# An adapter MLP and a gated recurrence on one core: fp32 products in four column tiles, and the output added on VectorE

## The chip, the core and the metric

One NeuronCore of a Trainium2 chip runs the whole program. The metric is device time in microseconds of one execution, in the median over runs. Five engines work side by side, each through its own instruction stream in order: TensorE (PE, matmuls into PSUM banks of 128 partitions x 512 fp32 columns), VectorE (DVE), ScalarE (ACT), GpSimd (POOL) and SyncE (SP, which here only starts DMAs). They wait for one another through semaphores.

## The reference

x is (32 sequences, 256 time steps, 256 features), cond is (32, 256). All is fp32.

```python
# layer 0: MLP with low-rank weights made from cond (rank R = 8)
c = layernorm(cond) * gamma + beta
w = gelu(c @ W1 + bias1) @ W2 + bias2            # -> a1, b1, a2, b2, each (B, 256, 8)
mid = gelu(x @ down + (x @ a2) @ b2.T)
z = x + (x + mid @ up.T + (mid @ b1) @ a1.T)     # x + L0(x), L0(x) = x + out
# layer 1: gated recurrence over the 256 time steps, h starts as cond
gate = sigmoid(h @ Wh.T + z_t @ Wz.T + b)
h = tanh(h * (1 - alpha) + gate * z_t)
y = z + h                                        # the output
```

## The kernel before, in words

Features lie on the partitions in two chunks of 128 (C = 2, the m of an output chunk, the k of a contracted one). The free dimension holds tokens. The 256 time steps are cut into NBLK = 16 blocks of TB = 16 steps; a block is 16 steps x 32 sequences = 512 tokens (TOK), one PSUM bank wide.

**The recurrence** sets the order of everything. One step is: `gate_h` on TensorE (L453: Wh times the last h, added into the `pre_gate` bank, which already holds Wz z + b), two `gate_tanh` on ScalarE (L623), two `scan` on VectorE (L764), two `state_tanh` on ScalarE (L630, which writes `h_all`), then the next `gate_h`. VectorE's `leak_h` (L755) writes the leaking term meanwhile. `gate_h` is four products (m, k) of 128 x 128 by 32 columns, each cut into four matmuls of 32 output rows with `tile_position=(0, 32 j)`: four column tiles of the array. Each fp32 matmul becomes two weight loads and two matmul instructions in the trace, so one step's `gate_h` is 32 matmuls and 32 weight loads.

**The side work** is everything else, cut by hand into pieces that each engine does between the parts of a step: `side_work(s, n)` on TensorE says what is done after `gate_h` of step s of block n. Within block n it makes block n + 1's up projection (`up_base`, `up_adapter`, steps 0 to 5) and its gate input (`gate_z`, steps 6, 7, 14, 15), and block n + 2's down projection (`project_x`, `down_base`, `down_adapter`, steps 6 to 13). Since TensorE works in order, a step's `gate_h` starts only when the side work of the step before is through.

**Precisions.** `down_base` and both adapters are fp32 over the whole array (each product of 512 columns two matmul instructions, L296; an adapter is two products of 256 columns, L334). `up_base` and `gate_z` are three fp32r products instead (hi x hi, lo x hi, hi x lo: parts "hh", "lh", "hl") of weights and data that were split before: `up_hi`, `up_lo`, `wz_hi`, `wz_lo` on VectorE in the run-up (L884, L885), `hid_hi` (L595) and `z_hi` (L602) on ScalarE, `hid_lo` (L743) and `z_lo` (L749) on VectorE, all in pieces of 256 columns. So that the split works, the gate's weights are scaled by a power of two that is found in the run-up (`w_max` to `w_unit_col`, L851 to L873), and `gate_tanh` undoes it through a register. The two projections (L271) and the making of the adapters (L492) are fp32 in four column tiles.

**The output.** z of block n is stored by SP from `z_hi` (L180), then GpSimd's queue adds `z_lo` (L250) and, at the end of the block, `h_all` (L257) to it in DRAM with accumulating DMAs, 512 KB each. Block 0's z goes through `yT`; the last block is added on VectorE (`y_piece`, L736) and stored in three pieces. SP loads a later block's x (L177) once z is made out of the x that lay there, at step 7, and stores `z_hi` right behind.

In the last block (and at some steps of the block before) no side work is left, and `keep_busy` issues three fp32r matmuls of 512 columns a step into an unused bank.

The run-up (to 43 us) loads the weights (the 8 MB of W2 in eight DMAs, the last landing at 26.4 us), makes the adapters, and does blocks 0 and 1's first stages.

Of the kernel before, what the change touches and what calls it, by code (L numbers as in the profile page):

```python
# [6 lines left out]
I32 = mybir.dt.int32  # L7
BF16 = mybir.dt.bfloat16
F32R = mybir.dt.float32r
# [4 lines left out]
P = 128  # L14
EPS = 1e-5


TOP = 2.0 ** 14
SMALLEST = 2.0 ** -40
EXPONENT = 0x7F800000  # L20
UNIT_BITS = float((254 + 14) << 23)

# [4 lines left out]
def build(nc, x, cond, small, Wt, up, down_in, w1_in, W2, b, out):  # L27
# [16 lines left out]
    with ExitStack() as ctx:  # L44
# [6 lines left out]
        def sem(name):  # L51
# [16 lines left out]
        up_hi, up_lo = (sb(f"up_{w}", [P, C, D], F32R) for w in ("hi", "lo"))  # L68
        wz_hi, wz_lo = (sb(f"wz_{w}", [P, C, D], F32R) for w in ("hi", "lo"))
        ones_bf = sb("ones_bf", [P, TOK], BF16)  # L70
        b_rows, b_rest = (sb(f"b_{w}", [P, D]) for w in ("rows", "rest"))
        b_hi, b_mid, b_part = (sb(f"b_{w}", [P, D], BF16) for w in ("hi", "mid", "part"))
        w1 = sb("w1", [P, C, D])
        ones_row = sb("ones_row", [1, P])
        w_max = sb("w_max", [P, 1])
        w_top = sb("w_top", [1, 1])
        w_pow = sb("w_pow", [1, 1])
        w_unit = sb("w_unit", [1, 1])
        w_half = sb("w_half", [1, 1])
        w_unit_col = sb("w_unit_col", [P, 1])  # L80
# [18 lines left out]
        b_col = sb("b_col", [P, C])  # L99
# [9 lines left out]
        hid_hi, hid_lo = (sb(f"hid_{w}", [P, C, TOK], F32R) for w in ("hi", "lo"))  # L109
        z_hi, z_lo = (sb(f"z_{w}", [P, C, TOK], F32R) for w in ("hi", "lo"))  # L110
# [4 lines left out]
        s_cond_in, s_small, s_b, s_w, s_up, s_down, s_w1 = (sem(n) for n in (  # L115
            "cond_landed", "small_landed", "b_landed", "w_landed", "up_landed", "down_landed", "w1_landed"))
        s_w2 = [[sem(f"w2_landed{i}{k}") for k in range(C)] for i in range(4)]
        s_zero, s_parts, s_bias = sem("zeroed"), sem("weight_parts_ready"), sem("bias_parts_ready")
        s_scaled = sem("weight_scaled")
# [10 lines left out]
        s_wmax, s_wmax_row = sem("weight_max_ready"), sem("weight_max_turned")  # L130
        s_unit, s_unit_ps = sem("weight_unit_ready"), sem("weight_unit_spread")
        s_half = sem("gate_scale_ready")

        x_landed = [sem(f"x_landed{p}") for p in range(2)]
        z_stored, z_added = sem("z_stored"), sem("z_added")
        h_added = [sem(f"h_added{p}") for p in range(2)]
        y_stored = sem("y_stored")
# [5 lines left out]
        z_first_made, z_first_stored = sem("z_first_made"), sem("z_first_stored")  # L143
        hid_hi_made, hid_lo_made = sem("hid_hi_made"), sem("hid_lo_made")
        z_hi_made, z_lo_made = sem("z_hi_made"), sem("z_lo_made")
# [13 lines left out]
        FIRST_LO = ((0, 0), (0, 1), (1, 0))  # L159
# [15 lines left out]
        def _(sp):  # L175
# [6 lines left out]
            def store_y(s0, s1):  # L182
                sp.dma_start(out[LAST].rearrange("p (c t) -> p c t", c=C)[:, :, s0 * B:s1 * B],
                             yT[:, :, s0 * B:s1 * B]).then_inc(y_stored, 16)
# [18 lines left out]
            for n in range(NBLK):  # L203
                if n + 2 < NBLK:

                    sp.wait_ge(z_made, 4 * (n + 1))
                    load_x(n + 2)
                if n == 0:
                    sp.wait_ge(z_first_made, 4)
                    store_z(0, yT[:, :, :], z_first_stored)  # L210
                if 1 <= n < LAST:
                    sp.wait_ge(z_hi_made, 4 * n)
                    store_z(n, z_hi[:, :, :].bitcast(F32), z_stored)
            for i, (s0, s1) in enumerate(TAIL):
                sp.wait_ge(y_made, 2 * (i + 1))
                store_y(s0, s1)
            sp.wait_ge(y_stored, 16 * len(TAIL))
            for p in range(2):
                sp.wait_ge(h_added[p], 16 * len([n for n in range(LAST) if n % 2 == p]))
            sp.wait_ge(z_stored, 16 * (LAST - 1))  # L220
            sp.wait_ge(z_first_stored, 16)
            sp.wait_ge(z_added, 16 * (LAST - 1))
# [3 lines left out]
        def _(pool):  # L226
# [15 lines left out]

            for n in range(LAST):

                if n + 1 < LAST:
                    pool.wait_ge(z_lo_made, 4 * (n + 1))
                    pool.wait_ge(z_stored, 16 * (n + 1))
                    pool.dma_start(out[n + 1], z_lo[:, :, :].rearrange("p c t -> p (c t)").bitcast(F32),  # L250
                                   accum_op=ALU.add).then_inc(z_added, 16)
                if n == 0:
                    pool.wait_ge(z_first_stored, 16)
                else:
                    pool.wait_ge(z_added, 16 * n)
                pool.wait_ge(h_made, 2 * TB * (n + 1))
                pool.dma_start(out[n], h_all[:, n % 2, :, :, :].rearrange("p c s b -> p (c s b)"),  # L257
                               accum_op=ALU.add).then_inc(h_added[n % 2], 16)
# [3 lines left out]
        def _(pe):  # L262
# [23 lines left out]
            def project_hid(n, g, bnk=mlp[0]):  # L286
                if g == 0:
                    pe.wait_ge(hid_made, 4 * (n + 1))
                    if bnk is mlp[0]:

                        pe.wait_ge(z_made, 4 * n)
                        pe.wait_ge(hid_hi_made, 4 * (n - 1) + 2)
                project(1, hid, g, v_made, bnk)

            def product(out_cols, weights, src, m, k, start=False, stop=False):
                return pe.matmul(out_cols, weights[:, k, m * P:(m + 1) * P], src, start=start, stop=stop,  # L296
                                 skip_group_check=True)

            def down_base(n, m, k, banks=mlp):
# [6 lines left out]
                product(banks[m][:, :], down, xT[:, n % 2, k, :], m, k, start=(k == 0))  # L306

            def up_base_f32(m, k):
                return product(mlp[m][:, :], upT, hid[:, k, :], m, k, start=(k == 0))


            def parts_product(cols, w_hi, w_lo, src_hi, src_lo, m, k, part, start=False):
                return product(cols, w_lo if part == "lh" else w_hi, src_lo if part == "hl" else src_hi, m, k,
                               start=start)

            def up_base(n, m, k, parts, t0=0, t1=TOK):

                for part in parts:
                    if part == "hh":

                        if k == 0 and m == 1:
                            pe.wait_ge(z_made, 4 * n)
                        if k == 0 and m == 0:
                            pe.wait_ge(v_masked, 2 * (n + 1))
                        pe.wait_ge(hid_hi_made, 4 * (n - 1) + 2 * (max(k, m) + 1))
                    if part == "hl":
                        pe.wait_ge(hid_lo_made, 4 * (n - 1) + 2 * (k + 1))
                    mm = parts_product(mlp[m][:, t0:t1], up_hi, up_lo, hid_hi[:, k, t0:t1], hid_lo[:, k, t0:t1],
                                       m, k, part, start=(k == 0 and part == "hh" and t0 == 0))
                return mm  # L330

            def adapter(rows, bank, src, m, groups):
                for g in groups:
                    mm = pe.matmul(by_batch(bank[:, :])[:, :, g * BG:(g + 1) * BG], rows[:, g, m * P:(m + 1) * P],  # L334
                                   src[:, g, :, :, :].rearrange("p s j b -> p s (j b)"), start=False,
                                   stop=(g == G - 1), skip_group_check=True)
                return mm

            def down_adapter(n, m, groups=(0, 1), banks=mlp):
                pe.wait_ge(u_masked, 2 * (n + 1))  # L340
                adapter(b2T, banks[m], u_sb, m, groups).then_inc(mid_made, 1)

            def up_adapter(n, m, groups=(0, 1)):
                pe.wait_ge(v_masked, 2 * n + groups[-1] + 1)
                return adapter(a1T, mlp[m], v_sb, m, groups)

# [12 lines left out]
            def gate_z(n, m, k, part, t0=0, t1=TOK):  # L359
# [3 lines left out]
                if part == "hh" and k == 1:  # L363
                    pe.wait_ge(bias_set, 4 * n)
# [12 lines left out]
            def side_work(s, n):  # L377
# [14 lines left out]
                if mid and s == 3:  # L392
                    up_adapter(n + 1, 1)
# [559 lines left out]
```

## Time and profile before

| what | value |
|---|---|
| device time, median of 3 runs | 426.28 us (425.16 to 430.03) |
| the profiled execution | 426.87 us, its span 425.1 us, granted clock 0.996 |
| PE busy, matmuls | 407.7 us (96%), 10192 |
| PE weight loads | 261.4 us (61%), 10193 |
| DVE busy | 303.4 us (71%) |
| ACT busy | 250.7 us (59%) |
| POOL busy | 28.0 us (7%) |
| DMA moved | 43.29 MB, mean 102 GB/s |

The span is what the trace covers; the time of the same execution is 1.77 us longer. Busy shares are of the span. A busy PE need not be the limit: ends of matmuls are modelled, and a matmul's duration holds its way through the array. Start to start is the safer reading, and the rows further down are mostly read so.

### The profile page before, as it was taken

Reading aid. Unit: us, or ns where it says so; the run is one execution under the profiler, and the core shown is the slowest. Engines: PE = TensorE matmul, PEld = TensorE weight load, DVE = VectorE, ACT = ScalarE, POOL = GpSimd, SP = SyncE. Lnnn points to the kernel's source line nnn. Section 1 sums busy time; section 2 is a strip of 40 time slices with the busy share of each in tenths; the row PEclk is TensorE's granted clock in tenths of the full one; section 3 lists DMA queues with packets and bytes.
Section 4 is the critical chain, followed back from the end, with each engine's and each line's share of the span. In section 5 each row is a group of like instructions: output and inputs, shape, how many; then the busy total and the mean of one; then the engine's idle time right before and its main releaser. Section 6 shows DMA issues by size and latency. Waiting matters only on the chain.

```text
span 425.1 us, 23417 instructions
## 1 busy us (share of the span) xinstructions
PE 407.7 (96%) x10192; PEld 261.4 (61%) x10193; DVE 303.4 (71%) x1321; ACT 250.7 (59%) x1284; POOL 28.0 (7%) x39
## 2 busy tenths in 40 slices
PE   6989999898989999899999999999999999999997
PEld 3446757556565666657575666667575757666564
DVE  3435777576767677677777777778778777777775
ACT  2123576465656666566566666666666767666443
POOL 2000001010000101000010101010000101010000
PEclk9999999899999999999999999999999999999999
DMA  7970136243363615336363625344453636151021
GB/s 284 422 317 2 53 81 153 49 112 66 102 103 101 103 27 131 52 102 103 103 103 103 96 67 103 55 124 73 109 96 103 103 103 103 55 80 26 12 44 53
DMA packets 11485, 43.29 MB, mean 102 GB/s; under 512 B 1491, under 2 KB 2166, under 8 KB 10358
## 3 DMA queue, kind: packets, MB, share of 16 engines
q0 software_dynamic: 4176, 15.21, 22.7%
q1 hardware_dynamic: 7200, 26.58, 18.7%
q8 instruction: 80, 1.31, 1.3%
q14 instruction: 23, 0.19, 0.1%
q10 hardware_dynamic: 6, 0.00, 0.0%
HBM read 18.19 MB, written 23.59 MB: 98 GB/s over the span
## 4 chain that ended last, share of the span: by engine, by line
PE 89%; DMA 5%; issue 2%; SPq 1%; DVE 1%; ACT 1%; DVEq 0%; ACTq 0%
PE mlp L296 32%; PE pre_gate L453 24%; PE mlp L334 15%; PE pre_gate L296 13%; DMA w<-in_W 5%; PE mlp L271 3%; DVE pre L764 1%; SPq L188 1%; PE pre_gate L334 0%; ACT pre L623 0%; ACT h_all L630 0%; PE pre_gate L492 0%; PE pre L492 0%; SPq L177 0%; PE pre_gate L567 0%
## 5 line engine op out<-in xcount | busy, mean ns | idle before, releaser
L764 DVE TENSOR_TENSOR_SCAN pre<-zp,pre 128x64 f32<-128x64 f32 x512 | 121.8, 283 | 92.0 <-ACT pre L623 91.9
L453 PEld LDWEIGHTS pre_gate<-h_all,wT 128*32 128x32 f32 x8160 | 91.9, 112 | 113.3 <-ACT h_all L630 104.2
L630 ACT ACTIVATE h_all<-pre 128x32 f32<-128x32 f32 x512 | 96.2, 198 | 61.3 <-DVE pre L764 61.0
L453 PE MATMUL pre_gate<-h_all,wT 128*32 128x32 f32 x8160 | 121.2, 200 | 7.5 <-issue 6.6
L623 ACT ACTIVATE pre<-pre_gate 128x32 f32<-128x32 f32 x512 | 69.8, 180 | 68.7 <-PE pre_gate L453 63.8
L755 DVE SCALAR_TENSOR_TENSOR pre<-h_all,leak_col,zp 128x32 f32<-128x32 f32 x510 | 105.6, 252 | 2.8 <-ACT h_all L630 0.2
L296 PE MATMUL mlp<-xT,down 128*128 128x512 f32 x120 | 69.1, 660 | 2.2 <-DMA xT<-in_x 2.2
L296 PE MATMUL mlp<-hid_hi,up_hi 128*128 128x512 f32 (+1 forms) x150 | 51.2, 384 | 0.0
L334 PE MATMUL mlp<-v_sb,a1T 128*128 128x256 f32 x128 | 35.9, 404 | 0.0
L334 PE MATMUL mlp<-u_sb,b2T 128*128 128x256 f32 x120 | 33.7, 404 | 0.0
L250 POOL DMA_DIRECT2D out<-z_lo x14 | 12.0, 859 | 322.0 <-DVE z_lo L749 258.1
L602 ACT ACTIVATE z_hi<-zp 128x256 fp32r<-128x256 f32 x60 | 26.6, 443 | 7.1 <-DVE zp L727 0.2
L296 PE MATMUL mlp<-hid_hi,up_lo 128*128 128x512 f32 (+1 forms) x75 | 28.5, 380 | 1.3 <-issue 1.3
L296 PEld LDWEIGHTS mlp<-hid_hi,up_hi 128*128 128x128 f32 x150 | 26.6, 188 | 5.0
L296 PE MATMUL pre_gate<-z_hi,wz_hi 128*128 128x512 f32 (+2 forms) x75 | 27.3, 430 | 0.2 <-ACT z_hi L602 0.2
L727 DVE SCALAR_TENSOR_TENSOR zp<-xT,mlp 128x256 f32<-128x256 f32 x64 | 26.0, 408 | 1.3 <-PE mlp L334 1.3
L592 ACT ACTIVATE hid<-mlp 128x256 f32<-128x256 f32 x60 | 22.7, 381 | 5.4 <-PE mlp L334 5.4
L743 DVE TENSOR_TENSOR hid_lo<-hid,hid_hi 128x256 fp32r<-128x256 f32 x60 | 24.4, 407 | 1.9 <-ACT hid_hi L595 1.7
L296 PE MATMUL mlp<-hid_lo,up_hi 128*128 128x512 f32 x60 | 25.3, 422 | 0.0
L749 DVE TENSOR_TENSOR z_lo<-zp,z_hi 128x256 fp32r<-128x256 f32 x60 | 24.4, 406 | 0.0
L334 PEld LDWEIGHTS mlp<-v_sb,a1T 128*128 128x128 f32 x128 | 21.8, 189 | 2.9
L616 ACT ACTIVATE pre_gate<-b_col 128x256 f32<-128x256 f32 x60 | 22.9, 381 | 0.0
(115 smaller groups left out, 315.4 us busy)
## 6 DMA issues: line engine op xcount, KB each, us to landing
xT<-in_x SPq DMA_DIRECT2D x16, 512.0 KB, 4.3
w<-in_W SPq DMA_DIRECT2D x8, 1024.0 KB, 15.0
out<-h_all POOLq DMA_DIRECT2D x15, 512.0 KB, 5.6
out<-z_hi SPq DMA_DIRECT2D x14, 512.0 KB, 5.2
out<-z_lo POOLq DMA_DIRECT2D x14, 512.0 KB, 5.3
wT<-in_Wt SPq DMA_DIRECT2D x1, 512.0 KB, 10.0
out<-yT SPq DMA_DIRECT2D x1, 512.0 KB, 2.9
down<-in_down SPq DMA_DIRECT2D x1, 256.0 KB, 3.0
```

The lines of the kernel that those rows point to most:

```text
L296: return pe.matmul(out_cols, weights[:, k, m * P:(m + 1) * P], src, start=start, stop=stop, skip_group_check=True)
L334: mm = pe.matmul(by_batch(bank[:, :])[:, :, g * BG:(g + 1) * BG], rows[:, g, m * P:(m + 1) * P], src[:, g, :, :, :].rearrange("p s j b -> ...
L453: mm = pe.matmul(pre_gate[n % 2][m][rows, s * B:(s + 1) * B], wT[:, k, m * P + j * P // NQ:m * P + (j + 1) * P // NQ], h_all[:, before, k, ...
L602: act.activation(z_hi[:, m, half_of(half)], zp[:, n % 2, m, half * SH:(half + 1) * SH, :, 1].rearrange("p s b -> p (s b)"), ACT.Copy).then ...
L616: act.activation(pre_gate[n % 2][m][:, half_of(half)], b_col[:, m:m + 1].broadcast_to([P, HALF]), ACT.Copy).then_inc(bias_set, 1)
L623: act.activation(gl[c][:, :, 0], pre_gate[n % 2][c][:, s * B:(s + 1) * B], ACT.Tanh, scale=gate_scale).then_inc(gate_out, 1)
L630: act.activation(h_all[:, n % 2, c, s, :], pre[c][:, :, 1], ACT.Tanh, scale=0.5).then_inc(h_made, 1)
L727: dve.scalar_tensor_tensor(zp[:, n % 2, m, half * SH:(half + 1) * SH, :, 1].rearrange("p s b -> p (s b)"), xT[:, n % 2, m, half_of(half)], ...
L743: dve.tensor_tensor(hid_lo[:, m, half_of(half)], hid[:, m, half_of(half)], hid_hi[:, m, half_of(half)].bitcast(F32), ALU.subtract).then_in ...
L749: dve.tensor_tensor(z_lo[:, m, half_of(half)], zp[:, n % 2, m, half * SH:(half + 1) * SH, :, 1].rearrange("p s b -> p (s b)"), z_hi[:, m, ...
L755: dve.scalar_tensor_tensor(gl[c][:, :, 1], state, leak_col[:, c:c + 1], zp[:, n % 2, c, s, :, 1], ALU.mult, ALU.add).then_inc(gate_ready[c ...
L764: dve.tensor_tensor_scan(pre[c].rearrange("p b j -> p (b j)"), zp[:, n % 2, c, s, :, :].rearrange("p b j -> p (b j)"), gl[c].rearrange("p ...
```

## The change

All matmuls of the loop become fp32 in four column tiles, by a helper `in_tiles` that cuts a product of 128 output rows into four of 32, as `gate_h` and the projections were already. The run-up's large products stay whole (`how=whole`). The fp32r parts and all that made them are gone: the splits on ScalarE and VectorE, the scale of the gate's weights and the search for it, the bias as a bf16 matmul (`first_bias` is a VectorE copy now). The side work of TensorE is cut anew in units of U = 32 columns. The output is no longer added in DRAM: VectorE adds y = z + h for every block in four pieces of 256 columns (two at steps 10 and 11, two at steps 2 and 3 of the next block), and SP stores each half block (256 KB, in pieces of 1 KB) once. SP's order is: store the first half of y (step 11), load the next x right behind, store the second half (step 3 of the next block). GpSimd's queue has no DMAs any more. `keep_busy` becomes one product of 256 columns in four tiles.

The core of the diff (run-up bookkeeping and declarations left out):

```diff
-            def store_z(n, part, stored):
-                sp.dma_start(out[n], part.rearrange("p c t -> p (c t)")).then_inc(stored, 16)
...
+            def store_y(n, s0, s1):
+                sp.dma_start(out[n].rearrange("p (c t) -> p c t", c=C)[:, :, s0 * B:s1 * B],
+                             yT[:, :, s0 * B:s1 * B]).then_inc(y_stored[0 if s0 == 0 else 1], 16)
...
+            load_next_x(0)
+            for n in range(LAST):
+                sp.wait_ge(y_made, 4 * n + 2)
+                store_y(n, 0, SH)
+                if n + 3 < NBLK:
+                    load_next_x(n + 1)
+                sp.wait_ge(y_made, 4 * n + 4)
+                store_y(n, SH, TB)
...
-            for n in range(LAST):
-
-                if n + 1 < LAST:
-                    pool.wait_ge(z_lo_made, 4 * (n + 1))
-                    pool.wait_ge(z_stored, 16 * (n + 1))
-                    pool.dma_start(out[n + 1], z_lo[:, :, :].rearrange("p c t -> p (c t)").bitcast(F32),
-                                   accum_op=ALU.add).then_inc(z_added, 16)
...
-                pool.dma_start(out[n], h_all[:, n % 2, :, :, :].rearrange("p c s b -> p (c s b)"),
-                               accum_op=ALU.add).then_inc(h_added[n % 2], 16)
...
+            def in_tiles(out_cols, weights, src, start=False, stop=False):
+
+                for j in range(NQ):
+                    rows = slice(j * P // NQ, (j + 1) * P // NQ)
+                    mm = pe.matmul(out_cols[rows], weights[:, rows], src, start=start, stop=stop,
+                                   skip_group_check=True, tile_position=(0, j * P // NQ))
+                return mm
...
             def keep_busy():
-                for _ in range(3):
-                    product(mlp[1][:, :], up_hi, hid_hi[:, 0, :], 0, 0, start=True, stop=True)
+                in_tiles(mlp[1][:, 0:HALF], down[:, 0, 0:P], xT[:, 0, 0, 0:HALF], start=True, stop=True)
+            U = TOK // 16
             def side_work(s, n):
...
-                    up_base(n + 1, 1, 0, ("hh",), 0, PIECE)
+                    up_base(n + 1, 1, 0, 0, 8 * U)
                 if mid and s == 1:
...
+                    up_base(n + 1, 1, 0, 8 * U, TOK)
+                    up_base(n + 1, 1, 1, 0, 10 * U)
                 if mid and s == 2:
...
+                    up_base(n + 1, 1, 1, 10 * U, TOK)
+                    up_base(n + 1, 0, 0, 0, 12 * U)
                 if mid and s == 3:
                     up_adapter(n + 1, 1)
+                    up_base(n + 1, 0, 0, 12 * U, 14 * U)
                 if mid and s == 4:
...
+                    up_base(n + 1, 0, 0, 14 * U, TOK)
+                    up_base(n + 1, 0, 1)
                 if mid and s == 5:
-                    up_adapter(n + 1, 0).then_inc(mlp_made, 1)
+                    up_adapter(n + 1, 0)
+                    pe.wait_ge(bias_set, 4 * (n + 1))
+                    gate_z(n + 1, 0, 1, 0, U)
...
+                    gate_z(n + 1, 0, 1, U, 9 * U)
                 if mid and s == 7:
...
+                    gate_z(n + 1, 0, 1, 9 * U, TOK)
+                    gate_z(n + 1, 1, 1, 0, 11 * U)
...
+                if mid and s in (8, 9, 10, 11, 12):
+                    gate_z(n + 1, 1, 1, (s + 3) * U, (s + 4) * U)
...
+                if mid and s == 14:
+                    gate_z(n + 1, 0, 0)
                 if mid and s == 15:
-                    gate_z(n + 1, 0, 0, "hl")
-                    gate_z(n + 1, 1, 0, "hl")
+                    gate_z(n + 1, 1, 0)
...
 # ScalarE, side work of a step
-                if mid and s in (4, 5):
-                    z_hi_piece(n + 1, 1, s - 4)
-                if mid and s in (6, 7):
-                    z_hi_piece(n + 1, 0, s - 6)
...
 # VectorE, side work of a step
-                if mid and s in (2, 3) and (n > 0 or (1, s - 2) not in FIRST_LO):
-                    hid_lo_piece(n + 1, 1, s - 2)
+                if n > 0 and s in (2, 3):
+                    y_piece(n - 1, s - 2, SH, TB)
...
-                if mid and s in (10, 11):
-                    z_lo_piece(n + 1, 1, s - 10)
-                if mid and s in (12, 13):
-                    z_lo_piece(n + 1, 0, s - 12)
-                if front and s in (14, 15):
-                    hid_lo_piece(n + 2, 0, s - 14)
+                if n < LAST and s in (10, 11):
+                    y_piece(n, s - 10, 0, SH)
```

## Rows read from the trace of the kernel before

**Rows 1.** The page, chain that ended last, shares of the span by line.
```profile
PE mlp L296 32%; PE pre_gate L453 24%; PE mlp L334 15%; PE pre_gate L296 13%; DMA w<-in_W 5%; PE mlp L271 3%; DVE pre L764 1%; SPq L188 1%; PE pre_gate L334 0%; ACT pre L623 0%; ACT h_all L630 0%; PE pre_gate L492 0%; PE pre L492 0%; SPq L177 0%; PE pre_gate L567 0%
```

**Rows 2.** The timeline, first and last `gate_h`, 254 steps apart.
```profile
44.97 0.46 PE L453 MATMUL pre_gate<-h_all,wT 128*32 128x32 f32 x32
...
420.87 0.47 PE L453 MATMUL pre_gate<-h_all,wT 128*32 128x32 f32 x32
```

**Rows 3.** The chain in order of time, block 6: start us, us, what.
```profile
205.66 0.39 PE pre_gate L453 x32
206.05 1.06 PE mlp L296 x2
...
211.62 0.40 issue
```

**Rows 4.** The timeline, two steps of block 6: start us, us, engine line, out<-in xcount.
```profile
201.44 0.46 PE L453 MATMUL pre_gate<-h_all,wT 128*32 128x32 f32 x32
...
201.72 0.67 PE L271 MATMUL mlp<-xT,adapt 128*32 128x64 f32 x32
...
202.32 0.44 PE L296 MATMUL pre_gate<-z_hi,wz_hi 128*128 128x384 f32 x1
...
205.59 0.46 PE L453 MATMUL pre_gate<-h_all,wT 128*32 128x32 f32 x32
...
205.98 1.13 PE L296 MATMUL mlp<-xT,down 128*128 128x512 f32 x2
...
207.04 0.46 PE L453 MATMUL pre_gate<-h_all,wT 128*32 128x32 f32 x32
```

**Rows 5.** The timeline, a step of the last block.
```profile
405.18 0.48 PE L453 MATMUL pre_gate<-h_all,wT 128*32 128x32 f32 x32
...
405.59 0.97 PE L296 MATMUL mlp<-hid_hi,up_hi 128*128 128x512 f32 x3
...
406.48 0.48 PE L453 MATMUL pre_gate<-h_all,wT 128*32 128x32 f32 x32
```

**Rows 6.** The timeline, making an adapter: two products of 512 columns in tiles.
```profile
14.86 1.92 PE L492 MATMUL pre_gate<-w,hidT 128*32 128x512 f32 x16
...
16.71 1.12 PE L296 MATMUL pre_gate<-xT,down 128*128 128x512 f32 x2
```

**Rows 7.** Groups by line: count, busy us, mean ns, idle before it.
```profile
L764 DVE TENSOR_TENSOR_SCAN pre<-zp,pre 128x64 f32<-128x64 f32 x512 | 121.8, 283 | 92.0 <-ACT pre L623 91.9
...
L749 DVE TENSOR_TENSOR z_lo<-zp,z_hi 128x256 fp32r<-128x256 f32 x60 | 24.4, 406 | 0.0
```

**Rows 8.** The page, DMA queues: packets, MB, share of 16 engines.
```profile
q8 instruction: 80, 1.31, 1.3%
```

**Rows 9.** DMA from 209.6 to 213.6 us: busy tenths in 40 slices, then queue 8.
```profile
DMA  1060000000000000000000000000000000060000
...
q8 instruction: 2, 0.03, 3.2%
```

**Rows 10.** DMA busy tenths in 40 slices, 204 to 210 us.
```profile
DMA  0000000090989500039366899999999998631040
```

**Rows 11.** DMA busy tenths in 40 slices, 43 to 47 us.
```profile
DMA  0000000009143959935749899797422000050000
```

**Rows 12.** The chain in order of time, block 1.
```profile
75.66 1.89 issue
```

**Rows 13.** Busy by engine in three stretches; the column before the last two: PEclk.
```profile
78.00:80.00 2.00, 2.00 (x64) 1.59 (x67) 1.40 (x7) 1.24 (x7) 0.00 (x0) 0.70 0.05 14
80.00:82.00 2.00, 2.00 (x51) 1.44 (x44) 1.05 (x7) 1.10 (x5) 0.00 (x0) 0.50 0.00 0
82.00:84.00 2.00, 2.00 (x38) 1.08 (x37) 1.37 (x8) 1.23 (x6) 0.00 (x0) 0.95 0.44 55
```

**Rows 14.** The chain at the end of the run-up.
```profile
38.82 0.38 PE pre_gate L349
39.20 0.81 PE pre_gate L567 x8
```

More of the change, by code:

```diff
@@ L305, in down_base @@
                         pe.wait_ge(u_masked, 2 * (n + 1))
[L306 to L329, printed above, removed]
-                return mm
@@ L332, in adapter @@
[L332 to L339, printed above, removed]
-                pe.wait_ge(u_masked, 2 * (n + 1))
-                adapter(b2T, banks[m], u_sb, m, groups).then_inc(mid_made, 1)
@@ L359, in gate_z @@
-            def gate_z(n, m, k, part, t0=0, t1=TOK):
-                made = z_lo_made if part == "hl" else z_hi_made
-                if part == "hh" and k == 1:
-                    pe.wait_ge(bias_set, 4 * n)
-                pe.wait_ge(made, 4 * (n - 1) + 2 * (2 - k))
-                parts_product(pre_gate[n % 2][m][:, t0:t1], wz_hi, wz_lo, z_hi[:, k, t0:t1], z_lo[:, k, t0:t1],
-                              m, k, part)
+                how(banks[m][:, :], down[:, k, m * P:(m + 1) * P], xT[:, n % 2, k, :], start=(k == 0))
@@ new lines, in up_base, with adapter @@
+            def up_base(n, m, k, t0=0, t1=TOK, how=in_tiles):
+                if n > 0 and k == 0 and t0 == 0:
+                    if m == 1:
+                        pe.wait_ge(z_made, 4 * n)
+                        pe.wait_ge(hid_made, 4 * (n + 1))
+                    else:
+                        pe.wait_ge(v_masked, 2 * (n + 1))
+                return how(mlp[m][:, t0:t1], upT[:, k, m * P:(m + 1) * P], hid[:, k, t0:t1],
+                           start=(k == 0 and t0 == 0))
+            def adapter(rows, bank, src, m, groups, how=in_tiles):
+                for g in groups:
+                    mm = how(by_batch(bank[:, :])[:, :, g * BG:(g + 1) * BG], rows[:, g, m * P:(m + 1) * P],
+                             src[:, g, :, :, :].rearrange("p s j b -> p s (j b)"), stop=(g == G - 1))
+                return mm
@@ L449, in gate_h @@
                 def gate_h(m, k, stop=False):
-                    for j in range(NQ):
-                        rows = slice(j * P // NQ, (j + 1) * P // NQ)
-                        mm = pe.matmul(pre_gate[n % 2][m][rows, s * B:(s + 1) * B],
-                                       wT[:, k, m * P + j * P // NQ:m * P + (j + 1) * P // NQ],
-                                       h_all[:, before, k, last, :], start=False, stop=stop, skip_group_check=True,
-                                       tile_position=(0, j * P // NQ))
-                    return mm
+                    return in_tiles(pre_gate[n % 2][m][:, s * B:(s + 1) * B], wT[:, k, m * P:(m + 1) * P],
+                                    h_all[:, before, k, last, :], stop=stop)
                 pe.wait_ge(h_made, 2 * (t - 1) + 1)
@@ L705, in _ @@
                     gate_tanh(n, s)
-                    if s == TB - 1 and n + 1 < NBLK:
-                        wait(act, h_added[(n + 1) % 2], 16 * ((n + 1) // 2))
                     early_side_work(s, n)
```

307 lines of the change are left out of this document (71 added, 236 removed).

## The prediction, made before the change ran

> **What bounds the kernel now.** I read four views in this order. The chain of waits by line [rows 1] is matmuls almost everywhere: side work (L296, L334) and `gate_h` (L453). The loop's first and last `gate_h` lie 375.9 us apart [rows 2], 254 steps, so 1.480 us a step; 45.0 us lie ahead of the first and 4.3 behind the last. In order of time, a step is then 0.39 of `gate_h` and 1.06 of side work [rows 3]. The timeline reads the same start to start [rows 4]: 0.39 from `gate_h` to a whole-array product, 1.06 from there to the next `gate_h`, together 1.45. In the last block [rows 5] three shorter products are the side work, and the step is 1.30, the same over the whole block: there TensorE has time left and the step is the round trip ScalarE, VectorE, ScalarE, TensorE. I take 1.305 as the recurrence's floor. So TensorE's side work costs 0.15 us in an ordinary step. What must be seen besides: `gate_h` to a *tiled* product is 0.28 (201.44 to 201.72, [rows 4]), to a whole one 0.39. Passing between the two ways costs 0.11 on entering, and it is paid at both ends of a step.
>
> **TensorE, per product.** Two products of 128 x 128 by 512 columns in four tiles took 1.85 from their start to the next whole one [rows 6]. Less the 0.11 of passing over that is 0.87 each, no slower than a whole fp32 product (1.06 with both passages). A unit of 32 columns is a sixteenth, 0.054. `up_base` and `gate_z` lose their three fp32r parts and get four times as many instructions. After the change a block holds 16 products of 16 units (4 up, 4 gate, 4 down, 4 adapter) = 13.9, two projections of 0.49 (0.60 in [rows 4] less the passage) = 1.0, and 16 `gate_h` of 0.28 = 4.5: 19.4 us, 1.21 a step. The fullest steps hold 18 units, 0.97 + 0.28 = 1.25. All of it is below 1.305, so by column time alone every step falls to the floor. Bounds for a tiled product: 0.87, and 0.93 if nothing of the 1.85 was passage; with 0.93 the fullest step is 1.33, a block about 0.2 longer.
>
> **Instructions, the term that decides.** Queue 8 brought 80 packets of 1.31 MB in all [rows 8], 16 KB each; with 20,385 matmul and weight-load instructions (table) that is 255 a packet, so these are TensorE's code. Packets start at 209.8 and 213.1 [rows 9]. Between them TensorE stands still with the reason "issue" until 212.02 [rows 3]: the code that began to arrive at 209.8 was usable 2.2 later, and the next packet began 1.1 after TensorE had moved into it. I read this as one packet in advance, asked for on entering the one before: 256 instructions can't take less than about 3.3 us. Before the change a block has 1024 instructions of `gate_h`, 128 of projections and 104 others, 1256, or 4.9 packets in some 23.3 us: 4.75 each, slack of 1.4. After it: 1024 + 128 + 31 calls of `in_tiles` at 16, 1648, or 6.44 packets. At the floor a block is 20.9 us, 3.25 a packet: no slack at all. With 3.35 a block is 21.6.
>
> On top come transfers in the way. With x and z_hi (1 MB) issued from 204.3 the engines are busy from 205.3 to 209.6 [rows 10], and the code packet starts only behind them; the price in that block was the 0.40 of [rows 3], in block 1 it was 1.89 [rows 12]. After the change the accumulating DMAs, half of the traffic, are gone; left are 256 KB of y and 512 KB of x behind one another at step 11, and 256 KB at step 3. x alone keeps the engines busy for 2.2 us [rows 11]. One request in six meets that window, with a delay between 0 and about 3; queued matmuls cover part. I take 0.5 a block (bounds 0 and 1.7): 22.1 us a block, 1.381 a step.
>
> **Edits that cost nothing.** VectorE: four z_lo and four hid_lo pieces go, four y pieces of the same shape come (0.41 each, [rows 7]); scan has 92 us of idle time ahead of it, and no step gets a second piece, so the recurrence covers them. The pieces wait for h of steps already made, and for a store of a block ago; nothing is queued behind them that could be late. ScalarE loses eight pieces a block, which were under the round trip; `h_added`, for which it waited at step 15, was long there. SP: the x load stands behind the wait for y's first half now and goes from step 7 to 11; it is needed at step 6 of the next block, 14 us later, against 2.2 us of transfer [rows 11]. If that cover were gone, PE would wait for x. Behind SP's second wait (step 3) stands only a store. POOL's queue is empty. `keep_busy` shrinks to 0.43 us; the last block stays at 1.305 and 80 instructions a step. Clock: TensorE's granted clock stood at full speed through idle parts like those of the last block, so I charge nothing; a bound is one block at half speed in `gate_h` only, 0.2 x 16 = 3 us.
>
> **Run-up.** It hangs on the W2 loads and then on TensorE; the scaling chain lies beside it. Out of the chain go the bias matmul, 0.38, and of the 0.81 of eight small whole products [rows 14] about 0.5, as 32 tiled ones cost like `gate_h`: start 0.9 earlier (bounds 0, where the VectorE bias copies turn late, and 1.5).
>
> **Sum.** 239 steps at 1.381 = 330.1; 15 of the last block at 1.305 = 19.6; 349.7 against 375.9: -26.2. Run-up -0.9. The profiled execution of 426.9 would be 399.8; it lies 0.6 above the median of the runs, 426.3, so 399.2 against that.
>
> **Rivals.**
> *Code keeps up.* Matmuls queued ahead could absorb a packet's delay. For it: the later blocks show few issue stalls. Against it: 3.25 of demand against 3.3. All steps at 1.305: 331.5 in the loop, -44.4 - 0.9: 381. The Trainium skill, "Runtime: NRT & Kernel Launch", section "Instruction fetch mechanics", says that crossing a 16 KiB boundary is mostly hidden; by that rule this rival holds. The 1.89 us of [rows 12] speak against that rule here.
> *Transfers hit every block fully.* 21.6 + 1.7 = 23.3 a block: 348.0 + 19.6, -8.3 - 0.9: 417.
> *Slower: stalls long enough to drop the clock.* After the 1.89 us stall the granted clock went to half, and the three stretches of 2 us [rows 13] have 0.70, 0.50 and 0.95: 1.7 us of full-speed work lost, TensorE being busy throughout. If each block's y and x transfers make such a stall, a block is 21.6 + 1.9 + 1.7 = 25.2: 376.4 + 19.6 = 396.0, +20.1 - 0.9: 445. A stall of 0.40 left the clock alone, one of 1.89 did not; somewhere between them this begins to decide.
> *The tiles lose.* If `gate_h` keeps its 0.39 among tiles and each of a step's two pieces costs 0.05 extra, a step is 0.39 + 0.97 + 0.10 = 1.46, no change: 423. Against it: 0.28 and 1.85 above.
>
> **Chances.** Forecast 0.45, code keeps up 0.20, full transfers 0.15, slower 0.08, tiles lose 0.06; the rest, 0.06, is spread on both sides of no change. The range 381 to 418 takes in the first three, whose ends it is made of. One per cent (422 to 430.5) is what a measurement can tell from no change. Faster: 0.45 + 0.20 + 0.15 and some of the rest, 0.84. Same: 0.08. Slower: 0.08.
>
> **What would show it.** In the profile after: `gate_h` to side work 0.28 in every step; steps of 1.31 between stalls; about 105 packets on queue 8, in the loop rarely under 3.3 us apart; "issue" at TensorE worth some 15 to 20 us, most of it behind step 11; VectorE idle ahead of scan on ScalarE. The forecast is wrong if quiet stretches have packets closer than 3.3 us (then 381), or if steps without an issue stall are over 1.33 (then tiles cost more than rows 6 say), or if the granted clock falls in many blocks.

## The result

The changed kernel takes 433.57 us (median of 4 runs, 430.38 to 435.66) where the kernel before, run beside it, takes 427.34 (425.16 to 430.03): ratio 1.0154, 95% interval 1.0106 to 1.0201. It is slower by 1.5%, a small difference, but one whose interval excludes no change. Forecast were 399.0 us and a range of 381 to 418. The profiled execution took 432.01 us, its span 430.3, at a mean granted clock of 1.000.

The page of the changed kernel: span, busy times, TensorE's granted clock in 40 slices, queues, and the chain that ended last by engine.

```profile
span 430.3 us, 29242 instructions
PE 380.4 (88%) x13292; PEld 221.0 (51%) x13292; DVE 285.6 (66%) x1239; ACT 208.1 (48%) x1160; POOL 3.0 (1%) x10
...
PEclk9999999999999999999999999999999999999999
...
q8 instruction: 104, 1.70, 1.7%
...
PE 81%; issue 9%; DMA 4%; ACT 2%; DVE 2%; SPq 1%; DVEq 0%
```

TensorE is busy for 27 us less than before, its clock was not lowered, and yet the end comes later. Two lines carry the reason: queue 8 brings 104 packets of code instead of the 80 of [rows 8], and "issue" holds 9% of the chain, where it held 2% before. The waits say who stands still for it (for whom, in total, times, longest).

```profile
PEld pre_gate L242 <- issue: 68.3, 167, 1.7
...
PE pre_gate L242 <- issue: 26.5, 42, 1.4
```

The first and last `gate_h`, which answer to [rows 2]:

```profile
43.77 0.44 PE L242 MATMUL pre_gate<-h_all,wT 128*32 128x32 f32 x30
...
425.90 0.51 PE L242 MATMUL pre_gate<-h_all,wT 128*32 128x32 f32 x32 [0.36 <-ACT h_all L505]
```

The 254 steps take 382.1 us, 1.504 each, against 375.9 before and 349.7 in the sum. The loop missed by 32.4 us, which is nearly the whole miss of the total (433.6 less 399.0 is 34.6). Now the same stretch of block 6 as in [rows 4], in the timeline (start, length, then what):

```profile
203.81 0.51 PE L242 MATMUL pre_gate<-h_all,wT 128*32 128x32 f32 x32
204.13 1.04 PE L242 MATMUL mlp<-xT,down 128*32 128x512 f32 x8
204.99 0.25 PE L242 MATMUL pre_gate<-zp,wT 128*32 128x32 f32 x8
205.11 0.51 PE L242 MATMUL pre_gate<-h_all,wT 128*32 128x32 f32 x32
...
206.42 0.51 PE L242 MATMUL pre_gate<-h_all,wT 128*32 128x32 f32 x32
...
212.40 0.44 PE L242 MATMUL pre_gate<-h_all,wT 128*32 128x32 f32 x23
214.27 0.28 PE L242 MATMUL pre_gate<-h_all,wT 128*32 128x32 f32 x9 [1.43 <-issue]
```

The first three `gate_h` start 1.30 and 1.31 apart, with 17 units of side work in each step: the steps themselves are what was forecast. Then one `gate_h` gets 23 of its 32 matmuls out and stands still for 1.43 us in the middle, for want of the other nine. That is no wait for data or for a bank: in the kernel's source the last sixteen of the 32 have one wait (for the second half of h) ahead of the first of them, and none after it.

Where such pauses stand says what they are. Count TensorE's records in order of their start (weight loads, matmuls and what its sequencer does). From 46 to 405 us there are 74 gaps of 0.5 us or more between one record and the next, and 50 of them stand at one and the same place of every 256 records; no other place has more than one. 256 is the number of instructions in a packet of queue 8.

How fast code comes is read in a stretch in which nothing else moves. The chain in order of time (start, length, what):

```profile
228.33 0.46 issue
228.79 0.47 PE pre_gate L242 x34
...
231.81 0.98 issue
232.79 0.28 PE pre_gate L242 x10
```

and the DMA's busy tenths in 40 slices from 229 to 233 and from 233 to 237 us, each with its queue 8:

```profile
DMA  0000000009000000000000000000000000000000
...
q8 instruction: 1, 0.02, 2.3%
```

```profile
DMA  0000000080000000000000079999998279931544
...
q8 instruction: 1, 0.02, 2.1%
```

TensorE moves on at 228.79; the next packet starts 1.1 us later, at 229.9, on an idle DMA; the code is usable at 232.79, 2.9 after that; the packet behind it starts at 233.8, again about 1.0 after TensorE moved on. One turn (from TensorE's move into one packet of code to its move into the next) takes 4.0 us here, and no other transfer was in its way. From 60 to 380 us the DMA view's line of queue 8 counts the turns:

```profile
q8 instruction: 85, 1.39, 1.8%
```

320 / 85 = 3.76 us a packet. Taking each packet's record by itself (93 in the loop, 72 of them with TensorE standing still for it) gives on average 1.31 from TensorE's move to the packet's start, 1.09 of transfer and 1.39 from its landing to the first matmul out of it: 3.79. Some turns are long because x and y are being moved: between 60 and 380 us six packets start over 4.5 us after the one before. The others are 3.67 apart in the mean.

### The profile page after: what moved, and what is told of

Read it like the earlier page. It is cut to its first block, busy times and chain, and to the rows that moved or that the text cites. A ratio compares the mean times of both kernels' runs of the same rounds, so it can differ in the third digit from the quotient of the medians.

```text
span 430.3 us, 29242 instructions
## 1 busy us (share of the span) xinstructions
PE 380.4 (88%) x13292; PEld 221.0 (51%) x13292; DVE 285.6 (66%) x1239; ACT 208.1 (48%) x1160; POOL 3.0 (1%) x10
## 4 chain that ended last, share of the span: by engine, by line
PE 81%; issue 9%; DMA 4%; ACT 2%; DVE 2%; SPq 1%; DVEq 0%
PE pre_gate L242 38%; PE mlp L242 37%; DMA w<-in_W 4%; PE mlp L215 4%; DVE pre L603 2%; PE mlp L248 1%; ACT h_all L505 1%; ACT pre L498 1%; SPq L151 1%; PE pre_gate L400 0%; PE pre_gate L248 0%; SPq L143 0%; DVE u_sb L569 0%; DVE adapt L664 0%; SPq L162 0%
## 5 line engine op out<-in xcount | busy, mean ns | idle before, releaser
L242 PE MATMUL pre_gate<-h_all,wT 128*32 128x32 f32 x8160 | 142.0, 200 | 30.6 <-issue 22.6
L242 PE MATMUL pre_gate<-zp,wT 128*32 128x32 f32 (+3 forms) x1384 | 94.8, 333 | 4.0 <-issue 3.9
L242 PE MATMUL mlp<-xT,down 128*32 128x512 f32 (+1 forms) x624 | 74.9, 535 | 0.7 <-issue 0.6
L242 PE MATMUL mlp<-hid,upT 128*32 128x256 f32 (+4 forms) x960 | 70.0, 381 | 2.1 <-issue 2.0
L242 PEld LDWEIGHTS pre_gate<-zp,wT 128*32 128x32 f32 x1384 | 44.5, 110 | 46.3 <-issue 39.6
L242 PE MATMUL mlp<-v_sb,a1T 128*32 128x256 f32 x512 | 36.3, 381 | 0.6 <-issue 0.5
L242 PEld LDWEIGHTS mlp<-hid,upT 128*32 128x32 f32 x960 | 26.8, 110 | 8.4 <-issue 4.1
L242 PE MATMUL mlp<-u_sb,b2T 128*32 128x256 f32 x448 | 30.3, 381 | 0.0
L587 DVE TENSOR_TENSOR yT<-zp,h_all 128x256 f32<-128x256 f32 (+2 forms) x66 | 26.2, 399 | 0.2 <-ACT h_all L505 0.2
L491 ACT ACTIVATE pre_gate<-small_sb 128x256 f32<-128x256 f32 x60 | 22.9, 382 | 0.0
```

Source lines behind the costliest of these rows:

```text
L242: mm = pe.matmul(out_cols[rows], weights[:, rows], src, start=start, stop=stop, skip_group_check=True, tile_position=(0, j * P // NQ))
L491: act.activation(pre_gate[n % 2][m][:, half_of(half)], cols[:, 4, m:m + 1].broadcast_to([P, HALF]), ACT.Copy).then_inc(bias_set, 1)
L587: dve.tensor_tensor(yT[:, c, s0 * B:s1 * B], zp[:, n % 2, c, s0:s1, :, 1].rearrange("p s b -> p (s b)"), h_all[:, n % 2, c, s0:s1, :].rear ...
```

## The experiments

Three theories stood. A: code comes at one packet of 256 instructions per turn of some 3.8 us, and the loop needs 6.44 packets a block. B: the tiled matmuls' columns are slower beside the rest than the run-up showed. C: transfers of x and y delay the code. The kernel before was timed anew beside each group of runs: medians 425.44 (e1 to e4), 427.24 (e5 to e8), 425.84 (e9, e10). Ratios are to those.

### e1: half the columns in the side work, as many instructions

```diff
             def in_tiles(out_cols, weights, src, start=False, stop=False):
+                if cut[0]:        # set around side_work
+                    w = out_cols.shape[1] // 2
+                    out_cols, src = out_cols[:, :w], src[:, :w]
```

> The changed kernel, with every tiled product of the loop's side work on the first half of its columns only (half of up, gate_z, down and adapter products is left out); gate_h, the projections and the number of instructions stay. Theory A (TensorE's code arrives at one packet of 256 instructions per some 3.8 us and that is the bound): no change, 430 to 435 us, issue stalls as before, 104 packets. Theory B (the tiled columns themselves take too long): the side work loses 7 us a block, so every step falls to 1.305 and the time to about 383. Theory C (the x and y transfers in the way of code): as A.

Measured: 438.75 us, 1.0286 (1.0233 to 1.0340). Two steps of it in the timeline, 2 of the 56 stops that its waits list:

```profile
200.41 0.51 PE L247 MATMUL pre_gate<-h_all,wT 128*32 128x32 f32 x32 [0.26 <-ACT h_all L512]
...
201.71 0.45 PE L247 MATMUL pre_gate<-h_all,wT 128*32 128x32 f32 x24 [0.30 <-ACT h_all L512]
202.87 0.27 PE L247 MATMUL pre_gate<-h_all,wT 128*32 128x32 f32 x8 [0.71 <-issue]
...
205.13 0.44 PE L247 MATMUL pre_gate<-h_all,wT 128*32 128x32 f32 x23
206.80 0.28 PE L247 MATMUL pre_gate<-h_all,wT 128*32 128x32 f32 x9 [1.23 <-issue]
```

```profile
PE pre_gate L247 <- issue: 41.6, 56, 2.1
```

Half of the columns gone, and nothing is gained: B falls. TensorE now waits for h as well (200.41 to 201.71, a step of 1.30 with 0.26 of idleness: the recurrence's floor), and what it saves in columns it spends waiting for code. That it is 5 us slower than the changed kernel I did not expect. The profiled execution is the longest of the four (445.54 us). In it the mean granted clock is 0.958, and the last slices stand at half speed, where the halved `keep_busy` leaves TensorE idle for longer:

```profile
PEclk9989999899999899999999999999989999998955
```

The half speed at the end costs little: the last block's steps are 1.38 instead of 1.31, 1.1 us in all. Another 2.5 us of this execution lie ahead of the loop (first `gate_h` at 46.31). Where the rest comes from stays open.

### e2: two tiles of 64 rows everywhere, half the instructions

```diff
-                for j in range(NQ):
-                    rows = slice(j * P // NQ, (j + 1) * P // NQ)
+                for j in range(2):
+                    rows = slice(j * P // 2, (j + 1) * P // 2)
```

> The changed kernel with in_tiles cutting a product into two column tiles of 64 output rows instead of four of 32, gate_h included: same columns, the instructions of a block fall from 1648 to 888 (3.5 packets). Theory A: the code keeps up, issue stalls in the loop under 5 us, steps at 1.31 to 1.36, the time 382 to 395. Theory B (tiles cost by columns or by passing between them): the same columns at half the number in parallel, so 430 or slower. Theory C: stalls only at the x loads, about 20 us under the changed kernel.

Measured: 420.55 us, 0.9889 (0.9852 to 0.9926), 56 packets, and no wait of a matmul for issue in its list. With half of the instructions the stops for code are gone, and without a change of what is computed the time falls by 13 us. It doesn't fall to the floor that A named, and the timeline says why:

```profile
200.22 0.64 PE L242 MATMUL pre_gate<-h_all,wT 128*64 128x32 f32 x16
200.69 1.05 PE L242 MATMUL mlp<-xT,down 128*64 128x512 f32 x4
...
201.66 0.64 PE L242 MATMUL pre_gate<-h_all,wT 128*64 128x32 f32 x16
...
203.11 0.64 PE L242 MATMUL pre_gate<-h_all,wT 128*64 128x32 f32 x16
```

`gate_h` to the side work is 0.47 here and 0.32 in four tiles (203.81 to 204.13 above), and the step is 1.44. So A's number for e2 missed by a term of its own: a short product is dearer in two tiles than in four. It lengthens the recurrence's round trip too. In the last block, where TensorE waits for h, a step is 1.38 or 1.39 instead of 1.31:

```profile
409.52 0.66 PE L242 MATMUL pre_gate<-h_all,wT 128*64 128x32 f32 x16 [0.26 <-ACT h_all L505]
...
410.90 0.66 PE L242 MATMUL pre_gate<-h_all,wT 128*64 128x32 f32 x16 [0.26 <-ACT h_all L505]
```

### e3: the changed kernel with 128 instructions more a block, the same columns

```diff
+                if split[0]:      # once in every second step
+                    split[0] = False
+                    w = out_cols.shape[1] // 2
+                    in_tiles(out_cols[:, :w], weights, src[:, :w], start, False)
+                    return in_tiles(out_cols[:, w:], weights, src[:, w:], False, stop)
```

> The changed kernel with one side product of every even step cut in two by columns: the same columns and the same result, 16 instructions more in 8 steps of a block, 128 a block, half a packet. Theory A: half a packet at 3.8 us is 1.9 us a block, 28 us in all: 455 to 465. Theory B and C: no change but for a fixed cost of eight small matmuls, at most 0.1 us in steps that have it free: 431 to 438.

Measured: 464.42 us, 1.0877 (1.0814 to 1.0940): 31 us above the changed kernel, for 1,920 instructions, 7.5 packets at 3.8 (28.5). From 60 to 380 us queue 8 has

```profile
q8 instruction: 84, 1.38, 1.9%
```

84 packets, as in e1 (83) and in the changed kernel (85). Three kernels, with half or all of the side work's columns and times from 434 to 464 us, use up code at one rate, 3.8 to 3.9 us a packet. That is A's claim in its plainest form. The chain says where the added time went:

```profile
PE 76%; issue 14%; DMA 4%; DVE 2%; ACT 2%; SPq 1%; DVEq 0%
```

14.0% of 463.8 us against 8.7% of 430.3: 27 us more of "issue". Neither B nor C has a term for that.

### e4: gate_h in four tiles, all side products whole

```diff
-            def adapter(rows, bank, src, m, groups, how=in_tiles):
+            def adapter(rows, bank, src, m, groups, how=whole):
...          (the same in up_base, down_base, down_adapter, gate_z)
```

> The changed kernel with all side products whole (128 x 128) in fp32, only gate_h and the projections in tiles: 1276 instructions a block, 5 packets. Theory A: 5 x 3.8 = 19 us is no bound, issue stalls fall to those of the kernel before (about 10 us); steps are 0.39 + 1.06 to 1.17, 1.45 to 1.56, so 425 to 436, about the time of both kernels, for another reason. Theory B: with the tiles gone and the same passages as before, also 425 to 436, so only the stalls in the trace tell the two apart here.

Measured: 442.92 us, 1.0404 (1.0372 to 1.0437); 81 packets, and again no matmul waits for issue. The number came out 7 us above A's. Three `gate_h` of it:

```profile
200.48 0.46 PE L242 MATMUL pre_gate<-h_all,wT 128*32 128x32 f32 x32
...
202.15 0.46 PE L242 MATMUL pre_gate<-h_all,wT 128*32 128x32 f32 x32
...
203.74 0.46 PE L242 MATMUL pre_gate<-h_all,wT 128*32 128x32 f32 x32
```

Steps of 1.59 to 1.67, TensorE busy for 97% of the span. Fewer instructions, but longer steps. I put that down to the passage between the ways at both ends of each step, and to the many small cuts of the new plan (a single unit of 32 columns, for one) in whole products; how it divides between the two was not tried. Between stalls the tiled steps (1.30) are the shorter ones; what they lack is code in time.

### e5: gate_h in four tiles, the side work in two

```diff
                 for s in range(TB):
+                    parts[0] = NQ
                     step(n, s)
+                    parts[0] = 2
                     side_work(s, n)
```

> The changed kernel with gate_h in four tiles of 32 as it is, and the side products in two tiles of 64: 1400 instructions a block, 5.5 packets. In two tiles everywhere gate_h to side work had become 0.43 instead of 0.29 and that bounded the step at 1.44. If passing between four and two tiles costs nothing: 5.5 x 3.8 = 20.8 us a block, about the floor of 20.9, 383 to 395 us. If it costs what passing to whole products does (0.11 on entering and some 0.1 on leaving): steps of 1.45 and 420 to 430.

Measured: 427.69 us, 1.0019 (0.9989 to 1.0050).

```profile
201.23 0.46 PE L244 MATMUL pre_gate<-h_all,wT 128*32 128x32 f32 x32
201.62 1.08 PE L244 MATMUL mlp<-xT,down 128*64 128x512 f32 x4
202.52 0.26 PE L244 MATMUL pre_gate<-zp,wT 128*64 128x32 f32 x4
202.71 0.46 PE L244 MATMUL pre_gate<-h_all,wT 128*32 128x32 f32 x32
```

The stalls are all but gone (89 packets; one wait of `pre_gate` for issue, 0.3 us), and the step is 1.48: `gate_h` to the side work is 0.39 again, as to a whole product in [rows 4]. On entering the side work, passing from four tiles to two costs what passing to the whole array does.

### e6: the changed kernel without the loads of x in the loop

```diff
                 store_y(n, 0, SH)
-                if n + 3 < NBLK:
-                    load_next_x(n + 1)
```

> The changed kernel without the loads of x inside the loop (blocks 2 to 15 read the x of blocks 0 and 1, so the output is another); y is still stored. Theory A with transfers as a small term: in the changed kernel one request a block waits some 1.5 to 1.9 us longer for its packet to start; without it 14 blocks lose that, less what was covered: 15 to 25 us faster than the changed kernel, 408 to 418, with packets still 3.4 to 3.9 us apart and most steps stalled as before. Theory C (transfers are the whole bound): issue stalls vanish, 385 to 390. If transfers don't matter: 433.

Measured: 431.69 us, 1.0103 (1.0064 to 1.0142), about 2 us below the changed kernel; its loop is 381.1 us against 382.1. Queue 8 has 85 packets from 60 to 380 us, as with the loads. C falls as the main cause, and my own number for this run (408 to 418) with it. How much the x loads cost is less clear than the 2 us look. The two kernels' runs overlap (430.58 to 434.13 here, 430.38 to 435.66 there). Of the six packets that start over 4.5 us after the one before, one is left; but the others are 3.75 us apart in the mean here, against 3.67, and no run shows why. The y stores were not taken out.

### e7: the changed kernel with its pieces cut less finely

```diff
-                    up_base(n + 1, 1, 1, 0, 10 * U)
+                    up_base(n + 1, 1, 1)
...
-                    up_base(n + 1, 1, 1, 10 * U, TOK)
-                    up_base(n + 1, 0, 0, 0, 12 * U)
+                    up_base(n + 1, 0, 0)
...
-                if mid and s in (8, 9, 10, 11, 12):
-                    gate_z(n + 1, 1, 1, (s + 3) * U, (s + 4) * U)
```

> The changed kernel with its own columns and tiles but fewer cuts: up and gate_z in 10 calls a block instead of 19 (steps 1 and 7 carry 24 units of 32 columns, all others 16 or less), 1504 instructions instead of 1648, 5.9 packets instead of 6.4. Theory A: 0.56 packets x 3.8 = 2.1 us a block less, up to 0.5 given back by the two long steps: 405 to 412 us. Theory B (columns or the balance of the steps count): two steps a block 0.27 longer, 8 us more than the changed kernel: 440.

Measured: 418.68 us, 0.9750 (0.9678 to 0.9823), 95 packets. 144 instructions a block fewer, the same products and columns, and 15 us less: this is e3 the other way round. The size was missed: expected were 405 to 412. Of the profiled execution (420.21 us, the longest of the four) 3.4 us lie ahead of the loop: its first `gate_h` starts at 47.22 instead of 43.77, after a stretch (20 to 34 us) with a granted clock of 0.80 and 0.64. The rest is in the loop. By the mean turn I had counted with 5.9 packets a block for 1,504 instructions; but 39 packets of 89 in its loop still stop TensorE, and the stops still hold 5% of the chain:

```profile
PE pre_gate L242 <- issue: 12.7, 16, 1.7
```

My reading, which no run tests by itself: demand isn't even. Steps of many short pieces need code faster than a turn gives it, and what a slack step leaves over isn't kept, as no trace here shows TensorE with more than one packet in advance.

### e8: the kernel before, without the accumulating DMAs

```diff
-                    pool.dma_start(out[n + 1], z_lo[:, :, :]..., accum_op=ALU.add)
...
-                pool.dma_start(out[n], h_all[:, n % 2, :, :, :]..., accum_op=ALU.add)
```

(with the waits of VectorE, ScalarE and SP for them)

> The kernel before, without its accumulating DMAs (z_lo and h are not added to the output, and nothing waits for them): the output part of the change by itself, as far as it can be had. Theory A: its instruction packets (4.9 a block) have 1.0 us of slack and stall only behind transfers, 7.9 us in the loop; with half of the traffic gone most of that goes: 417 to 422 us. If accumulating DMAs cost nothing here: 425.

Measured: 418.13 us, 0.9777 (0.9727 to 0.9826), inside what was expected. "issue" falls from 2.3% of the chain between 60 and 380 us to 0.4%, and one wait is left:

```profile
PE pre_gate L439 <- issue: 1.1, 1, 1.1
```

Over the whole loop, 9.2 us shorter here, "issue" falls from 2.3% of 376 us to 0.5% of 367, which is 6.8 us. In the trace of the kernel before, five stalls of more than 1 us stand in the chain, at 75.66, 97.65, 122.17, 147.01 and 171.39, and at each of them the accumulating DMAs' queue was moving data just ahead of the code packet. So the kernel before did lose to transfers, 9 us, most of it to GpSimd's by way of code. The change takes them out, and that part of it is a gain. All the rest of the change, laid on a kernel that without them stands at 418, costs 15 us. The stall of 0.40 in [rows 3] was of the other kind: the packet stood behind x and z_hi, which SP moves, and the one wait left in e8 (at 178.10) comes 6 us after such a pair was issued.

### e9: e7, with the adapters' products whole

```diff
-            def adapter(rows, bank, src, m, groups, how=in_tiles):
+            def adapter(rows, bank, src, m, groups, how=whole):
...
-            def down_adapter(n, m, banks=mlp, how=in_tiles):
+            def down_adapter(n, m, banks=mlp, how=whole):
```

> The kernel with fewer cuts, and in addition the four adapter products of a block whole (8 instructions each instead of 32): 1408 instructions a block, 5.5 packets. Theory A: 5.5 x 3.8 = 20.8 us is under what the steps need, 10 tiled steps at 1.305, 4 whole ones at 1.45 and two long ones at 1.57 = 22.0 us a block: 395 to 405 us, against 418.7 with fewer cuts alone, and under 10 us of issue stalls. If what helped with fewer cuts was something else than the count of instructions (fewer short products), the four passages a block only cost: 425.

Measured: 409.02 us, 0.9584 (0.9517 to 0.9651): 4.2% faster than the kernel before, 24 us below the changed one. 90 packets, and the waits for issue are

```profile
PE pre_gate L242 <- issue: 3.1, 6, 0.8
```

A block has 1,408 instructions here, 5.5 packets, 20.9 us at 3.79: just what a block takes at the floor. Its timeline shows what keeps it off the floor, and why the forecast was 4 us short:

```profile
203.25 0.51 PE L242 MATMUL pre_gate<-h_all,wT 128*32 128x32 f32 x32
...
204.56 0.51 PE L242 MATMUL pre_gate<-h_all,wT 128*32 128x32 f32 x32
204.88 1.48 PE L242 MATMUL mlp<-hid,upT 128*32 128x256 f32 x16
206.18 0.45 PE L242 MATMUL pre_gate<-h_all,wT 128*32 128x32 f32 x30
...
207.42 0.51 PE L242 MATMUL pre_gate<-h_all,wT 128*32 128x32 f32 x32
207.86 1.13 PE L248 MATMUL mlp<-v_sb,a1T 128*128 128x256 f32 x4
208.92 0.46 PE L242 MATMUL pre_gate<-h_all,wT 128*32 128x32 f32 x32
```

A tiled step is 1.31, the step with a long run of `up_base` 1.6 (204.56 to 206.18), the step with a whole adapter 1.50. Fewer instructions are bought with longer steps.

### e10: e9 with the longest steps evened out

```diff
-                    up_base(n + 1, 1, 1)
+                    up_base(n + 1, 1, 1, 0, 12 * U)
...
-                    up_base(n + 1, 0, 0)
+                    up_base(n + 1, 1, 1, 12 * U, TOK)
+                    up_base(n + 1, 0, 0)
```

(gate_z in the same way, a last piece of 4 units at step 8)

> The same with the two long steps of a block spread (steps 1, 2, 7 and 8 carry 20 units instead of 24 and 16): 1440 instructions, 5.6 packets. Theory A: the steps need 21.7 us a block, the packets 5.6 x 3.8 = 21.3, both near: 393 to 405 us, within 4 us of the run beside it.

Measured: 410.14 us, 0.9606 (0.9538 to 0.9675), within 4 us of e9 as expected and not to be told from it, but outside the 393 to 405. The shorter steps are paid for with 32 instructions a block; its 92 packets stop TensorE at `pre_gate` 11 times instead of 6.

## Why the prediction was wrong, by its steps

- **TensorE's steps: right but for a small term.** A product of 512 columns in four tiles was put at 0.87; 204.13 to 204.99 is 0.86. `gate_h` to side work was put at 0.28 and is 0.32 or 0.33, which stayed without effect. Steps between stalls are 1.30 to 1.31. The rival "the tiles lose" falls.
- **The floor of 1.305: right.** e1 shows it with TensorE idle in it.
- **Counts: right.** 1,648 instructions a block, about 105 packets; there are 104.
- **The failed step: the size of a packet's turn.** The text had the mechanism, one packet ahead, asked for on entering the one before, and called it the term that decides. It then put the turn at 3.35 us, from the one pair of packets in [rows 9]: 1.1 from TensorE's move to the packet, 2.2 from the packet to use. That pair stood at the short end: the quiet turn shown above is 4.0, and the mean is 1.31 and 2.48, 3.79 together. By the sum's own form, 6.44 packets at 3.79 are 24.4 us a block; 239 steps of 1.525 and 15 of 1.305 make 384.1, against 382.1 measured. That only shows that the books close, since the mean comes out of the same loop and holds the long turns behind x and y. With those left out it is 3.67, 23.6 a block, still 2.0 above the forecast's 21.6. The test of the term is e3: 7.5 packets more at 3.8 us were put at 28 us before it ran, and 31 came. The text had noted "no slack at all" at 3.25 of demand. At such a point each 0.1 us of turn is worth 0.64 a block, 9.7 us in 15 blocks, so the bounds should have gone over the turn before anything else. The range was made of code that keeps up at one end and of transfers at the other; a turn longer than 3.35 was in neither. The trace of before had few packets that TensorE waited for, which was a reason for wide bounds, not for none.
- **The transfers' term: not the miss.** 0.5 a block was taken, up to 1.7. Taking x out gives back 1 us of the loop, 0.1 a block (e6), though the long turns go with it; so 0.5 was rather too large, and no run here settles its size. Stalls aren't "most of it behind step 11", they lie at 72 of 93 packets. The rival "transfers hit every block fully" falls. In the kernel before, the 1.89 us of [rows 12] came of the accumulating DMAs (e8), which the change removes, and told nothing about transfers that stayed; the 0.40 of [rows 3] was behind x and z_hi.
- **Code keeps up: falls.** The Trainium skill, "Runtime: NRT & Kernel Launch", section "Instruction fetch mechanics", says that crossing a 16 KiB boundary of code is mostly hidden. In e2 and e8 that is so (no wait of `pre_gate` for issue in the one, 1.1 us in all in the other), in the changed kernel it is not: 10% of the chain from 60 to 380 us. What divides these runs is whether 256 instructions last TensorE longer than a turn (4.75 us of them in the kernel before, 3.25 at the floor in the changed one).
- **The slower rival: right in sign, wrong in cause.** It had the clock drop after long stalls. Stalls of up to 1.4 us come 42 times at `pre_gate`, and the granted clock is full in all 40 slices.
- **The run-up: about right.** 0.9 earlier was said; the first `gate_h` is 1.2 earlier (43.77 against 44.97). In e3 and e6, whose run-up is the same, it stands at 44.04 and 44.19, a gain of 0.8 or 0.9. In e1 and e7, with the same run-up again, it stands at 46.31 and 47.22, 1.3 and 2.3 later than before; their granted clock from 30 to 34 us was 0.85 and 0.64. So one execution's run-up can be off by more than this whole term.
- **VectorE's adds and SP's new order: put at nothing, rightly as far as the waits show.** None of y's pieces or stores shows in the waits that matter, and taking away the accumulating DMAs is worth 9 us (e8), which my sum held only inside the transfers' term.

The measured sum is then: −9 for the accumulating DMAs, and +15 for all the rest. In that rest, 392 instructions a block more, which TensorE can't be given in time, outweigh what each ordinary step between stalls gains (0.15 us).

**Open:** what makes one turn 3.3 and another 4.0 us with idle DMA engines; the traces show its three parts (the transfer of 16 KB alone took 0.88 us in some, and 1.45 in the packet at 229.9 shown above) and no cause for their spread. Whether the y stores add to it was not tried.

## What to carry to other kernels

Count instructions per microsecond, not only columns: here TensorE was not given more than 256 instructions (matmuls and weight loads) in some 3.8 us, and cutting fp32 products into four tiles took it past that while every step looked shorter. When a term has no slack, take its time from many of its occurrences, and put the range over that time first. The better version came from using tiles where they spare a passage and whole or uncut products where they spare instructions (e9, 409.0 us).

## What the hardware showed that I had not expected

- Code came at one low rate: 83 to 85 packets in 320 us in four kernels (changed, e1, e3, e6), whatever the columns and the x loads.
- A `gate_h` of four short products takes 0.47 us to the next start in two tiles of 64 (16 matmuls) and 0.32 in four of 32 (32 matmuls): more instructions, less time.
- Going from four tiles to two costs as much as going from four to the whole array: 0.39 instead of 0.32 ahead of the side work. Going back from two to four costs some 0.07 more behind it (e5, 0.19 from the last unit to `gate_h`, against 0.12).
- Accumulating DMAs of 1 MB a block cost the kernel before 9 us (e8), at least 6.8 of them by way of TensorE's code and not of data that it needed.
